# Two of four attention matrices loaded behind the table stream instead of inside it

## The edit

The loads of the matrices of V and O no longer stand after the first six chunks. They are issued behind the last table tiles, into ring slots 2 and 3, once the last chunk in these slots has been used. ScalarE takes both magnitudes after its last squares; V is scaled and rounded on VectorE and its sign is taken on ScalarE at the end of the token stage. Of O only the scale is made there; its rounding comes behind VectorE's constants in attention, its sign in ScalarE's first attention steps. The last four LoRA rows are copied to H by ScalarE at the start of attention instead of at the end of the token stage. Q and K are handled as before.

```diff
+def late_weights(W):
+    return [W[:, LATE_SLOT + i, 0:KT, :] for i in range(2)]
+LATE_SLOT = 2
...
 # embed
+        o_tot_ps = cross_ps[:, 0:1]
+        EARLY_WEIGHTS = 2
-        w_f = [H[:, SEQS - (4 - n) * KT:SEQS - (3 - n) * KT, :] for n in range(4)]
+        w_f = [H[:, SEQS - (4 - n) * KT:SEQS - (3 - n) * KT, :] for n in range(EARLY_WEIGHTS)] + late_weights(W)
...
 # embed, sync
-            for n in range(4):
+            for n in range(EARLY_WEIGHTS):
                 sp.dma_start(w_f[n], attn_ws[n].rearrange("(k p) c -> p k c", p=P)).then_inc(attn_in, 16)
...
             for c in range(LOOSE, CHUNKS):
                 load_tiles(c)
+            for n in range(EARLY_WEIGHTS, 4):
+                last = LOOSE - SLOTS + LATE_SLOT + n - EARLY_WEIGHTS
+                sp.wait_ge(summed, done(last))
+                sp.wait_ge(added, done(last))
+                sp.dma_start(w_f[n], attn_ws[n].rearrange("(k p) c -> p k c", p=P)).then_inc(w_in[LATE_SLOT + n - EARLY_WEIGHTS], 16)
...
 # embed, scalar
-                    if isinstance(g, int) and g == 1 and q < 4:
+                    if isinstance(g, int) and g == 1 and q < EARLY_WEIGHTS:
                         magnitudes(q)
-                    elif isinstance(g, int) and g in (2, 3) and q in (3, 5):
-                        ternary((g - 2) * 2 + q // 4)
+                    elif isinstance(g, int) and g == 2 and q in (3, 5):
+                        ternary(q // 4)
...
-            for j in range(SEQ_GROUP):
-                take_lora(TRIPS - 1, j)
+            for n in range(EARLY_WEIGHTS, 4):
+                magnitudes(n)
+            ternary(2)
+            act.wait_ge(w_step, 3)
...
 # embed, vector
             dve.tensor_copy(total[:, :], total_ps).then_inc(terms_made, 1)
+            scales(1, w_tot_ps[:, 2:3], 2, 3)
+            rounded(2)
             dve.wait_ge(rooted, 1)
             dve.tensor_tensor(row_scale[:, :], root[:, :], mag[:, :], ALU.mult).then_inc(scale_made, 1)
             dve.wait_ge(spread, 1)
             dve.tensor_copy(S_bc[:, :], misc_ps[:, :]).then_inc(terms_made, 1)
+            scales(2, o_tot_ps, 3, 4)
+            dve.wait_ge(w_scaled, 6)
...
 # embed, tensor
+            lora(TRIPS - 1)
             pe.wait_ge(terms_made, PRODUCT)
             add_up(acc[:, 0, :], ones[:, 0:1], False, True).then_inc(totalled, 1)
-            lora(TRIPS - 1)
-            keep_busy(1)
+            add_magnitudes(w_tot_ps[:, 2:3], 2, 3)
+            keep_busy(2)
...
             mm.then_inc(spread, 1)
+            add_magnitudes(o_tot_ps, 3, 4)
             keep_busy(1)
...
 # attend, scalar
+            act.wait_ge(lora_done, TRIPS)
+            for j in range(SEQ_GROUP):
+                act.activation(row(H, SEQS - SEQ_GROUP + j), S[:, j, :], ACT.Copy).then_inc(lora_free, 1)
+            def ternary_o():
+                act.wait_ge(w_rounded, 4)
+                act.wait_ge(small_made, 3)
+                act.activation(wT[3][:, :, :], w_o, ACT.Sign, bias=minus_rounder[:, :]).then_inc(w_step, 1)
...
                     act.activation(scale_bc[:, :], bank[1][:, 0:T], ACT.Copy).then_inc(scale_bc_done, 1)
+                    if ahead2.i == 0:
+                        ternary_o()
...
 # attend, vector, last of constants()
+                dve.tensor_scalar(w_o, w_o, w_inv[:, 3:4], ROUNDER, ALU.mult, ALU.add).then_inc(w_rounded, 1)
...
 # attend, tensor
             for _ in range(6):
-                pe.matmul(S[:, 0, :], ones[:, :], S_bc[:, :], start=True, stop=True)
+                pe.matmul(bank[0][:, :], ones[:, :], S_bc[:, :], start=True, stop=True)
...
+                    if isinstance(back1.i, int) and back1.i == 0:
+                        pe.wait_ge(w_step, 4)
                     for k in range(KT):
                         mm = pe.matmul(bank[2][:, :], aqT[:, k, :], wT[3][:, k, :], start=(k == 0), stop=(k == KT - 1))
...
+                    if isinstance(ahead1.i, int) and ahead1.i == 0:
+                        pe.wait_ge(lora_free, SEQS)
```

More of the change, by code:

```diff
@@ L75, in add_table_row, with embed @@
                             compute_op=ALU.add).then_inc(h_in[i % ROW_SLOTS], 16)
-def embed(nc, W, S, ids, table, lora_a_rows, lora_a_t, lora_b_t, magnitude_t, attn_ws, H, rows_i, h_in, wT, w_scale, S_bc, ident, ones):
+def embed(nc, W, S, ids, table, lora_a_rows, lora_a_t, lora_b_t, magnitude_t, attn_ws, H, rows_i, h_in, wT, w_scale, w_inv, S_bc, w_rounded, w_step, lora_done, lora_free, ident, ones):
     with ExitStack() as ctx:
@@ L109, in embed @@
         w_sum = sb("w_sum", [P, 4])
-        w_inv = sb("w_inv", [P, 4])
         minus_rounder = sb("minus_rounder", [P, 1])
@@ L122, in embed @@
         w_in = [sem(f"w_in{i}") for i in range(SLOTS)]
+        EARLY_WEIGHTS = 2
         LOOSE_TILES = (CHUNKS - SLOTS * TRIPS) * CHUNK_TILES
-        tile_in = [(s, 16 * TRIPS) for s in w_in[0:2]] + [(ids_in, 16), (a_in[0], 16), (a_in[1], 16), (attn_in, 16 * 4), (b_in, 16 * (GROUPS + 1))]
+        tile_in = [(s, 16 * TRIPS) for s in w_in[0:2]] + [(ids_in, 16), (a_in[0], 16), (a_in[1], 16), (attn_in, 16 * EARLY_WEIGHTS), (b_in, 16 * (GROUPS + 1))]
         tile_in += [(sem(f"tile_in{i}"), 0) for i in range(LOOSE_TILES - len(tile_in))]
@@ L130, in embed @@
         gram_done, terms_made, totalled = sem("gram_done"), sem("terms_made"), sem("totalled")
-        grouped, group_turned, group_copied, lora_done, lora_free = sem("grouped"), sem("group_turned"), sem("group_copied"), sem("lora_done"), sem("lora_free")
-        w_abs, w_tot, w_scaled, w_rounded, w_step = sem("w_abs"), sem("w_tot"), sem("w_scaled"), sem("w_rounded"), sem("w_step")
+        grouped, group_turned, group_copied = sem("grouped"), sem("group_turned"), sem("group_copied")
+        w_abs, w_tot, w_scaled = sem("w_abs"), sem("w_tot"), sem("w_scaled")
         rooted, scale_made, spread = sem("rooted"), sem("scale_made"), sem("spread")
@@ L225, in magnitudes @@
             def magnitudes(n):
-                act.wait_ge(attn_in, 16 * 4)
+                if n < EARLY_WEIGHTS:
+                    act.wait_ge(attn_in, 16 * EARLY_WEIGHTS)
+                else:
+                    act.wait_ge(w_in[LATE_SLOT + n - EARLY_WEIGHTS], 16 * (TRIPS + 1))
                 act.activation(wT[n][:, :, :], w_f[n], ACT.Abs, accum_out=w_sum[:, n:n + 1]).then_inc(w_abs, 1)
@@ L272, in _ @@
                 trip(g)
-            act.wait_ge(w_step, 4)
+            act.wait_ge(w_step, EARLY_WEIGHTS)
             with act.Fori(0, TRIPS - 5) as g:
@@ L329, in group_rows, with scales @@
                                   LORA_SCALE, None, ALU.mult).then_inc(grouped, 1)
[L331 to L335, removed]
+            def scales(i, totals, a, b):
+                dve.wait_ge(w_tot, i + 1)
+                dve.tensor_scalar(w_scale[:, a:b], totals, 1.0 / (D * D), QUANT_MIN, ALU.mult, ALU.max).then_inc(w_scaled, 1)
+                dve.wait_ge(w_scaled, i * 2 + 1)
+                dve.reciprocal(w_inv[:, a:b], w_scale[:, a:b]).then_inc(w_scaled, 1)
             def rounded(n):
-                dve.wait_ge(w_scaled, 2)
-                dve.wait_ge(w_abs, 4)
+                dve.wait_ge(w_scaled, 2 if n < EARLY_WEIGHTS else 4)
+                dve.wait_ge(w_abs, EARLY_WEIGHTS if n < EARLY_WEIGHTS else n + 1)
                 dve.tensor_scalar(w_f[n], w_f[n], w_inv[:, n:n + 1], ROUNDER, ALU.mult, ALU.add).then_inc(w_rounded, 1)
@@ L354, in trip @@
                     if q == 0 and isinstance(g, int) and g == 2:
-                        scales()
-                    if q in (2, 4) and isinstance(g, int) and g in (2, 3):
-                        rounded((g - 2) * 2 + q // 2 - 1)
+                        scales(0, w_tot_ps[:, 0:EARLY_WEIGHTS], 0, EARLY_WEIGHTS)
+                    if q in (2, 4) and isinstance(g, int) and g == 2:
+                        rounded(q // 2 - 1)
             for g in range(4):
@@ L475, in trip, with add_magnitudes @@
                     if q == 5 and g == 1:
-                        pe.wait_ge(w_abs, 4)
-                        pe.matmul(w_tot_ps, ones[:, :], w_sum[:, :], start=True, stop=True).then_inc(w_tot, 1)
+                        add_magnitudes(w_tot_ps[:, 0:EARLY_WEIGHTS], 0, EARLY_WEIGHTS)
+            def add_magnitudes(to, a, b):
+                pe.wait_ge(w_abs, b)
+                pe.matmul(to, ones[:, :], w_sum[:, a:b], start=True, stop=True).then_inc(w_tot, 1)
             def add_up(source, weights, first, last):
@@ L608, in __init__, with attend @@
         self.next = self.i + 1
-def attend(nc, first, y, z2, table, packed, w_stage, router_t, x2_dram, x2T_dram, H, rows_i, h_in, wT, w_scale, S_bc, ident, ones, gate_values, gate_experts):
+def attend(nc, first, W, y, z2, table, packed, w_stage, router_t, x2_dram, x2T_dram, H, rows_i, h_in, wT, w_scale, w_inv, S_bc, w_rounded, w_step, lora_done, lora_free, ident, ones, gate_values, gate_experts):
     with ExitStack() as ctx:
@@ L703, in down_part @@
             return v[:, j * D:(j + 1) * D]
+        w_o = late_weights(W)[1]
```

(15 more changed lines are left out.)

## What the kernel has to compute

```python
# token stage
result = weight[x] + einsum('bsr,rd->bsd', lora_A.T[x], lora_B.T) * 2.0
direction = weight + lora_A.T @ lora_B.T * 2.0
h = result * magnitude * sqrt(sum(direction * direction, axis=0))
# attention: q, k, v and the output o go through this linear layer
def _weight_quant(w):
    scale = 1.0 / clip(mean(abs(w)), 1e-05, None)
    return clip(round(w * scale), -1.0, 1.0) / scale
def _bitlinear(x, w):
    return _act_quant(x) @ _weight_quant(w).T
h = h + _L0_attn_ref(_layernorm(h), w_q, w_k, w_v, w_o)
h = h + _L0_ffn_ref(_layernorm(h), ...)        # 8 experts, top 2, and a shared one
```

## Where the time went without the edit

| | |
|---|---|
| runs, us | 1479.66, 1486.5, 1893.55; median 1486.5 |
| span of the profiled execution, us | 1480.5 |
| busy share of the span | PE 93%, DVE 76%, ACT 59%, POOL 27% |
| token stage in the profiled execution | 0 to about 206 us |
| table loads | 48 of 1280 KB (9.5 us from issue to landing, median), 10 of 256 KB (5.7 us) |
| loads of w_q, w_k, w_v, w_o | 1024 KB each |

### Profiler output for the unedited kernel

How to read it: one execution, slowest core, us unless ns; L and a number is a source line. 1 busy time by engine, 2 the same in 40 slices (tenths; PEclk the granted TensorE clock), 3 DMA queues, 4 the chain that set the end, 5 groups by cost and what they waited for, 6 DMA issues and landing times.

```text
span 1480.5 us, 37357 instructions
## 1 busy us (share of the span) xinstructions
PE 1382.4 (93%) x14187; PEld 1130.0 (76%) x14250; DVE 1119.5 (76%) x2214; ACT 871.1 (59%) x1501; POOL 396.4 (27%) x470
## 2 busy tenths in 40 slices
PE   6587879999999998999999999999999999999997
PEld 1121237777777776999999999988989889999997
DVE  3377768999999985786557777878778777677776
ACT  4688847777778875433235666666566665433331
POOL 6500054444444431022111211111111110133333
PEclk9899999999999999999999999999999999999999
DMA  9999962223223211221115778777777776444365
GB/s 341 386 374 367 412 178 59 67 72 78 64 71 78 57 59 72 81 94 43 43 44 196 269 244 271 248 258 246 264 270 237 257 252 240 155 139 135 128 230 195
DMA packets 77905, 269.41 MB, mean 182 GB/s; under 512 B 9696, under 2 KB 10336, under 8 KB 71392
## 3 DMA queue, kind: packets, MB, share of 16 engines
q1 hardware_dynamic: 61360, 223.88, 41.8%
q0 software_dynamic: 16432, 44.05, 11.3%
HBM read 224.12 MB, written 43.78 MB: 181 GB/s over the span
## 4 chain that ended last, share of the span: by engine, by line
PE 27%; DVE 12%; issue 10%; ACT 8%; DMA 3%; another core or an unknown queue 0%; DVEq 0%; ACTq 0%; SPq 0%
PE up_ps L554 4%; PE up_ps L556 4%; PE up_ps L555 4%; DVE w_split L1740 4%; ACT w_split L1658 4%; DMA w_stage<-packed 3%; PE down_ps L555 3%; PE down_ps L556 3%; PE down_ps L554 3%; DVE h L1882 2%; ACT h_hi L1681 1%; DVE w_split L1741 1%; PE S L555 1%; PE S L554 1%; PE S L556 1%
## 5 line engine op out<-in xcount | busy, mean ns | idle before, releaser
L554 PE MATMUL up_ps<-xT_hi,w_split 128*128 128x256 f32 x1008 | 289.4, 287 | 10.5 <-DVE h L1901 8.6
L556 PE MATMUL up_ps<-xT_hi,w_split 128*128 128x256 f32 x1008 | 285.8, 284 | 0.0
L555 PE MATMUL up_ps<-xT_lo,w_split 128*128 128x256 f32 x1008 | 285.7, 283 | 0.0
L1681 ACT ACTIVATE h_hi<-h 128x256 fp32r<-128x256 f32 (+1 forms) x192 | 80.2, 418 | 267.3 <-DVE h L1882 206.3
L554 PEld LDWEIGHTS up_ps<-xT_hi,w_split 128*128 128x128 f32 x1008 | 193.4, 192 | 14.3 <-issue 11.8
L555 PEld LDWEIGHTS up_ps<-xT_lo,w_split 128*128 128x128 f32 x1008 | 193.6, 192 | 1.2
L556 PEld LDWEIGHTS up_ps<-xT_hi,w_split 128*128 128x128 f32 x1008 | 193.6, 192 | 0.0
L1626 POOL DMA_INDIRECT xr<-x_rows,slot_tokens x71 | 76.7, 1081 | 420.4 <-PE S L2045 376.0
L1658 ACT ACTIVATE w_split<-w_stage 128x1408 fp32r<-128x1408 f32 (+1 forms) x120 | 165.6, 1411 | 21.4 <-DMA w_stage<-packed 19.7
L554 PE MATMUL down_ps<-w_split,h_hi 128*128 128x512 f32 (+1 forms) x405 | 159.7, 394 | 4.3 <-DVE H L1860 4.3
L556 PE MATMUL down_ps<-w_split,h_lo 128*128 128x512 f32 (+1 forms) x405 | 160.8, 397 | 0.0
(11 more groups left out here) (322 smaller groups left out, 3371.9 us busy)
## 6 DMA issues: line engine op xcount, KB each, us to landing
W<-table SPq DMA_DIRECT2D x48, 1280.0 KB, 9.5
w_stage<-packed SPq DMA_DIRECT2D x80, 704.0 KB
w_stage<-packed SPq DMA_DIRECT2D x40, 768.0 KB, 4.4
slot_rows<-y_rows SPq DMA_DIRECT2D x32, 512.0 KB
xr<-x_turned SPq DMA_DIRECT2D x31, 512.0 KB
x_rows<-x SPq DMA_DIRECT2D x32, 256.0 KB, 2.1
x_turned<-x2T SPq DMA_DIRECT2D x32, 256.0 KB, 3.8
out<-H SPq DMA_DIRECT2D x32, 256.0 KB
```

The costliest lines, as they stand in the source:

```text
L554: pe.matmul(out, a_hi, b_hi, start=first, stop=False)
L555: pe.matmul(out, a_hi, b_lo, start=False, stop=False)
L556: return pe.matmul(out, a_lo, b_hi, start=False, stop=last)
L1681: act.activation(h_hi[odd][0:f, j, :], h[0:f, j, :], ACT.Copy).then_inc(h_hi_done, 1)
```

## Measured

The kernel now needs 0.62% less time.

| | before | after |
|---|---|---|
| median, us | 1485.95 (4 runs) | 1473.53 (4 runs, 1471.08 to 1475.92) |
| ratio, 95% interval | | 0.9938 (0.992 to 0.9957) |
| span of the profiled execution, us | 1480.5 | 1470.2 |
| start of attention (its first VectorE instruction), us | 206.97 | 195.22 |

One run of the kernel before took 1893.55 us; the ratio leaves it out. So the ratio is not the quotient of the two medians, which lie 12.4 us apart. It stands for a gain of 0.62%, about 9 us; 3.8 us were forecast. In the two traces attention starts 206.97 - 195.22 = 11.75 us earlier, so the gain is made in the token stage.

A forecast was written before the change was run, and what follows sets the result against it. The prediction took the token stage as bound by its table stream until about 190 us: 5.2 us gained, less 0.9 in its tail and 0.5 in attention, about 3.8 us faster, so 1482 us, range 1474 to 1489.

The forecast's parts named there:

- the sum: Whole kernel: token stage 4.3 us earlier, 0.5 us lost in attention, loop and experts unchanged; about 3.8 us faster, 0.3%.
- The stream is bound by its transfers until 190 us: Token stage: its table stream sets the time until about 190 us, read from DMA share 1.01 at 160 to 180 us.
- 2.1 MB fewer ahead of the last table tile are 5.2 us: Table stream: with V and O loaded behind it, the last table tile lands 5.2 us earlier.
- The end of the token stage gives 0.9 us back: Token stage's tail: V's scale and rounding make it 0.5 us longer, O's scale another 0.4 us.
- 0.5 us are lost in the filling of attention's pipeline: Start of attention: O's sign of 2.0 us on ScalarE falls into the pipeline's filling and costs 0.5 us.
- The strongest way to the other side: End of token stage: V and O land late, some 6 us of work stands in series; about 1490 us, no own chance.

## Review

### Why the prediction had the direction and missed the size

The forecast was 1482 us, 3.8 us faster, with a range of 1474 to 1489; measured were 1473.5 us, just under the range, and a gain of 0.62% or 9 us. **The main cause of the measured gain is ScalarE's time in the table stream, which the sum did not have at all.** Two magnitudes (1.90 us each, with 0.19 us to read their sums) and two signs (2.00 us each) left trips 1 to 3 of the ring, together 8.2 us, and the stream ran ahead by 6.2 us between chunks 6 and 24 (counted from 0). With the two loads issued at their old place and only this work late, the stream still gained 6.3 us there and the kernel took 0.9962 of the time before (0.9945 to 0.9978), 5.6 us less. With the loads late and equal work put back into those trips, the gain there was 0.4 us.

- *The stream is bound by its transfers until 190 us.* This step failed. It was read from the stretch from 160 to 180 us, where the DMA share is 1.01, and carried over to the whole stage. From 60 to 160 us the share was 0.96 at 370 GB/s, and 403 GB/s once the work had gone. In trip 1 ScalarE's instructions followed each other without idle time, VectorE waited for its squares (1.8 us each at chunks 8 and 9), and a slot is loaded again only once its squares have been added up. So what ScalarE does beside the squares there delays the stream until the transfers take over. Of the 6.2 us, 8.66 - 5.95 = 2.7 us came with the two magnitudes, which are 4.2 us of work (chunk 10: squares at 69.03 before, 60.37 after, where ScalarE had waited 0.96 us for TensorE), and 3.5 us around the signs. VectorE's two roundings (1.28 us each) left together with the signs, so what the signs, the roundings and ScalarE's waits for them (0.61 and 1.33 us) cost each was not separated.
- *2.1 MB fewer ahead of the last table tile are 5.2 us.* Right as a mechanism, and of about the right size in three of four traces with late loads: chunk 6 came 5.8 to 6.3 us earlier where the DMA moved 400 GB/s or more from 20 to 60 us, and 0.9 us earlier where it moved 358. In the time this half was worth less: with the loads late but equal work put back the kernel took 0.9989 of the time before in one comparison and 0.9974 in another, 1.6 and 3.9 us less, with the cost of handling V and O late already in it.
- *The end of the token stage gives 0.9 us back.* Close. The last squares of the stage came 12.33 us earlier (197.55 before, 185.22 after), attention 11.75: 0.6 us. V's sign ended 0.4 us behind S_bc, about with it, as forecast, and both magnitudes lay in time in which ScalarE would have idled.
- *0.5 us are lost in the filling of attention's pipeline.* 0.8 us were, but on another engine than was thought. The first output of the layer norm, y, came 210.71 - 199.76 = 10.95 us earlier instead of 11.75, since the power with which GpSimd makes its reciprocal standard deviation took 1.46 us instead of 0.66. That the size came out near was luck. From there the lead keeps: 11.05 us at the last sequence's y.
- *The strongest way to the other side, loads that land too late for the chain behind them,* did not come about: ScalarE began V's magnitude right after its last squares, at 186.28, with no wait noted.

### What to carry to other kernels

Work that leaves a streamed stage is worth much of its time (here 6.2 of 8.2 us) wherever its engine, not the transfers, paces the ring; read that stretch by stretch, since one full window near the end says nothing of the trips before it. The sign is instructions on one engine that follow each other with no idle time while the DMA rate is below what the same stream reaches elsewhere, all the more where the DMA share falls below full too (here 0.92 from 100 to 120 us). The rate alone is no sign: 358 GB/s was also seen at a share of 1.01. And follow one marker, here the squares of a numbered chunk, through both traces: the steps in its lead show which instructions paid.

### What the runs showed of the hardware

A tiny GpSimd instruction took longer beside a short VectorE one. The timeline of the kernel before, and then of the kernel after, where V's rounding (L359) and O's (L998) run on VectorE beside it:

```profile
202.69 1.05 POOL L221 TENSOR_TENSOR root<-total,half 128x4 f32<-128x4 f32 x1 [2.83 <-DVE total L388]
...
209.65 0.66 POOL L795 TENSOR_TENSOR rstd<-rstd,minus_half 128x1 f32<-128x1 f32 x1
```

```profile
190.37 1.63 POOL L234 TENSOR_TENSOR root<-total,half 128x4 f32<-128x4 f32 x1 [1.69 <-DVE total L406]
...
190.67 1.29 DVE L359 TENSOR_SCALAR W<-W,w_inv 128x2048 f32<-128x2048 f32 x1
...
197.91 1.46 POOL L826 TENSOR_TENSOR rstd<-rstd,minus_half 128x1 f32<-128x1 f32 x1
198.05 1.28 DVE L998 TENSOR_SCALAR W<-W,w_inv 128x2048 f32<-128x2048 f32 x1
```

The second of them has one element per partition and lasted until VectorE's ended (199.37 and 199.33), 0.80 us longer than alone, on the path to the first y; VectorE's took the same 1.28 us as elsewhere. Likewise the square root of the column norms took 1.63 us instead of 1.05 beside V's rounding, and ended 0.04 us behind it. In all five traces of kernels with these roundings the two took 1.46 and 1.62 to 1.63 us. The Trainium skill, "SBUF — State Buffer", section "SBUF: two separate sides", says that GpSimd shares a pair of SBUF ports with VectorE's instructions in a two-port mode as an exclusive lock: whichever starts first holds it for its whole instruction, and the other blocks. The trace agrees with the blocking to the end of VectorE's instruction, but not with who blocks, as far as the noted starts go: GpSimd's instruction was the one that took longer, though it is noted as the first to start, by 0.14 and 0.30 us. No run here moved a rounding away on its own, so the port as the cause is not shown.

Loads of the same bytes in the first 60 us ran at 358 GB/s in one execution and at 400 in another of the same kernel, both at a DMA share of 1.01, on two chips; the cause is not shown. So a lead read from one pair of traces in that stretch can be off by some 5 us.
